# Softmax sums of half the heads moved from two engines to accumulating DMAs

**Profiler page.** How to read it: one execution, slowest core, us unless ns; L and a number is a source line. 1 busy time by engine, 2 the same in 40 slices (tenths; PEclk the granted TensorE clock), 3 DMA queues, 4 the chain that set the end, 5 groups by cost and what they waited for, 6 DMA issues and landing times. The chain is left out here.

```text
span 4013.4 us, 40186 instructions
## 1 busy us (share of the span) xinstructions
PE 3450.9 (86%) x13616; PEld 2022.4 (50%) x13616; DVE 2596.3 (65%) x2238; ACT 1416.7 (35%) x1487; POOL 1634.7 (41%) x685
## 2 busy tenths in 40 slices
PE   5889889899899889889899896999999699387876
PEld 2444444444444444444444443777777588265654
DVE  2766856766766866866866853677777533466766
ACT  1352442352352352352452442222222121244443
POOL 1553553453453453553553562333333200234335
PEclk8999999999999999999999997999999799598988
DMA  2111111211211211111111111000000200201000
GB/s 82 43 43 47 49 43 43 53 43 43 53 43 43 53 43 43 53 43 45 51 43 48 37 43 43 11 31 31 21 21 32 97 3 1 111 21 39 24 31 32
DMA packets 50076, 168.34 MB, mean 42 GB/s; under 512 B 9056, under 2 KB 10080, under 8 KB 49632
## 3 DMA queue, kind: packets, MB, share of 16 engines
q1 hardware_dynamic: 47712, 157.56, 12.7%
q0 software_dynamic: 2176, 8.39, 0.5%
HBM read 48.21 MB, written 33.55 MB: 20 GB/s over the span
## 5 line engine op out<-in xcount | busy, mean ns | idle before, releaser
L1021 DVE TENSOR_REDUCE l_mcol<-l_slot 128x1 f32<-128x1024 f32 x640 | 765.5, 1219 | 380.1 <-PE l_slot L722 368.9
L497 POOL TENSOR_TENSOR l_sums<-l_sums,l_probs 128x1024 f32<-128x1024 f32 x320 | 845.0, 2641 | 177.2 <-ACT l_probs L582 156.2
L722 PE MATMUL l_slot<-l_stack 96*128 96x512 f32 (+2 forms) x2304 | 776.2, 458 | 110.8 <-DVE l_mcol L1021 45.2
L582 ACT ACTIVATE l_probs<-l_slot 128x1024 f32<-128x1024 f32 x640 | 637.5, 1024 | 615.3 <-PE l_slot L722 302.6
L722 PEld LDWEIGHTS l_slot<-l_stack 96*128 96x128 f32 (+2 forms) x2304 | 412.2, 200 | 562.1 <-ACT l_probs L582 216.3
L817 PE MATMUL l_out<-l_probs,l_v 128*32 128x512 f32 x2048 | 282.2, 627 | 0.0
L858 PE MATMUL l_out<-l_probs,l_v 128*128 128x512 f32 x512 | 249.0, 612 | 28.9 <-ACT l_probs L582 28.9
L497 POOL TENSOR_TENSOR l_sums<-l_probs 128x1024 f32<-128x1024 f32 x64 | 152.4, 2381 | 275.0 <-ACT l_probs L582 264.8
L849 PE MATMUL l_slot<-l_stack 128*128 128x512 f32 x768 | 259.5, 446 | 0.0
L1035 DVE TENSOR_TENSOR l_sums<-l_sums,l_probs 128x1024 f32<-128x1024 f32 x96 | 231.0, 2406 | 2.2 <-POOL l_sums L497 2.2
L504 POOL TENSOR_TENSOR l_qm_km<-l_qm_km,l_combined 128x1024 fp32r<-128x1024 f32 x32 | 75.4, 2355 | 340.2 <-ACT l_combined L629 340.2
(11 more groups left out here) (274 smaller groups left out, 6071.5 us busy)
## 6 DMA issues: line engine op xcount, KB each, us to landing
l_stack<-l_probs SPq DMA_DIRECT2D x384, 128.0 KB, 2.6
l_x<-x SPq DMA_DIRECT2D x32, 1024.0 KB, 4.9
l_stack<-l_combined SPq DMA_DIRECT2D x16, 1024.0 KB, 6.5
l_stack<-l_qm_km SPq DMA_DIRECT2D x16, 1024.0 KB, 8.0
l_combined<-x SPq DMA_DIRECT2D x8, 1024.0 KB, 5.9
x<-l_qm_km SPq DMA_DIRECT2D x8, 1024.0 KB, 4.0
x<-l_res SPq DMA_DIRECT2D x8, 1024.0 KB, 4.0
x<-l_x SPq DMA_DIRECT2D x8, 1024.0 KB, 4.1
```

The source lines that it names most:

```text
L497: pool.tensor_tensor(dst, dst if t > 1 else pr[:, tile_at[hd, 0] % RING], pr[:, tile_at[hd, t] % RING], ALU.add)\
L582: act.activation(pr[:, e % RING], slots.tile(f"s_{hd}_{t}")[:], ACT.Exp, scale=scale).then_inc(exped.sem, 1)
L722: mm = pe.matmul(out, l, r[:, h * HALF:(h + 1) * HALF], start=i == 0, stop=i == len(left) - 1)
L1021: dve.tensor_reduce(mcol[:, i, t:t + 1], slots.tile(job)[:], AX.X, ALU.max).then_inc(slots.free_sem(job), 1)
```

**Timings so far.**

- time, median of 3 runs: 4012.71 us (4006.64 to 4013.43)
- the profiled execution: its time, its span: 4015.09 us, 4013.4 us
- TensorE matmuls busy: 3450.9 us, 86%
- VectorE busy: 2596.3 us, 65%
- ScalarE busy: 1416.7 us, 35%
- GpSimd busy: 1634.7 us, 41%
- VectorE's additions of exponentials (L1035), without the first of each head: 96 of 2406 ns, 231.0 us
- GpSimd's additions of exponentials (L497), without the first of each head: 320 of 2641 ns, 845.0 us
- bytes moved by DMA: 168.34 MB, mean 42 GB/s

**Computes.**

```python
def _L0_conv_ref(x, ...):
    ...
    qh = split_heads(sh @ wq.T)
    kh = split_heads(enc @ wk.T)
    vh = split_heads(enc @ wv.T)
    scores = jnp.einsum('bhqd,bhkd->bhqk', qh, kh) / math.sqrt(hd)
    probs = jax.nn.softmax(scores, axis=-1)
    standard_out = jnp.einsum('bhqk,bhkd->bhqd', probs, vh)
    ...
    for wqm, wkm, wvm in ((wq0, wk0, wv0), (wq1, wk1, wv1)):
        ...
        parts.append(jnp.einsum('bqk,bkd->bqd', jax.nn.softmax(sc, axis=-1), vm))
```

**Change tried.** Heads three and four of each group are no longer added by GpSimd and VectorE. For each group the sync engine starts their sums with one plain DMA of two tiles (the exponentials of `t` = 0, 1 MB) from the ring into `acc`. For each `t` from 1 to 6 GpSimd issues one accumulating DMA of 1 MB, after its own additions of heads one and two of that `t`; it waits for the one before to have landed. ScalarE's write to a place of the ring waits for the DMA that reads it, and `group_den` waits for the last one of its group.

```diff
-    POOL_TILES = 6
-
-    def by_pool(hd, t):
-        return hd in bigs or any(hd in group[0:2] or (hd == group[2] and t < POOL_TILES) for group in heads)
+    def by_dma(hd):
+        return any(hd in group[HG // 2:] for group in heads)
...
+    DMA_ADDS = NT - 2
...
+            def begin_sums(n, g):
+
+                sp.wait_ge(exped.sem, exped.at(n, tile_at[heads[g][HG - 1], 0] + 1))
+                sp.sem_inc(beginning.sem, 1)
+                if g:
+                    slots.wait_full(sp, n, "den_g0")
+                else:
+                    sp.wait_ge(vecs.sem, vecs.done(n, "msh1"))
+                first = tile_at[heads[g][HG // 2], 0] % RING
+                sp.dma_start(acc[:, HG // 2:HG], pr[:, first:first + HG // 2]).then_inc(sums_begun.sem, 16)
...
-                for hd in moved_rows[:-BIG]:
+                for hd in heads[0][:-1]:
+                    row(n, hd)
+                begin_sums(n, 0)
+                for hd in heads[1][:-1]:
                     row(n, hd)
                 move_big(n)
+                begin_sums(n, 1)
...
+            def raise_sums(n, g, t):
+
+                pool.wait_ge(exped.sem, exped.at(n, tile_at[heads[g][HG - 1], t] + 1))
+                if t > 1:
+                    pool.wait_ge(sums_raised.sem, sums_raised.at(n, 16 * (g * DMA_ADDS + t - 1)))
+                else:
+                    pool.wait_ge(sums_begun.sem, sums_begun.at(n, 16 * (g + 1)))
+                pool.sem_inc(raising.sem, 1)
+                first = tile_at[heads[g][HG // 2], t] % RING
+                pool.dma_start(acc[:, HG // 2:HG], pr[:, first:first + HG // 2], accum_op=ALU.add).then_inc(sums_raised.sem, 16)
...
-                    for j in range(HG):
-                        if (heads[g][j], t) in adds[0]:
+                    if 0 < t < NT - 1:
+                        for j in range(HG // 2):
                             add(n, heads[g][j], t, acc[:, j])
+                        raise_sums(n, g, t)
...
+                    elif by_dma(before[0]):
+                        g = before[0] in heads[1]
+                        if before[1]:
+                            act.wait_ge(sums_raised.sem, sums_raised.at(n, 16 * (g * DMA_ADDS + before[1])))
+                        else:
+                            act.wait_ge(sums_begun.sem, sums_begun.at(n, 16 * (g + 1)))
...
-                for e in range(2):
-                    last = [tile for tile in adds[e] if tile[0] in heads[g]][-1]
-                    pe.wait_ge(added[e].sem, added[e].at(n, added_at[last]))
+                pe.wait_ge(added.sem, added.at(n, added_at[heads[g][HG // 2 - 1], NT - 2]))
+                pe.wait_ge(sums_raised.sem, sums_raised.at(n, 16 * (g + 1) * DMA_ADDS))
...
-            def group_add(n, g, j, t):
-
-                hd = heads[g][j]
-                if (hd, t) not in adds[1]:
-                    return
...
-                dve.tensor_tensor(acc[:, j], acc[:, j] if t > 1 else pr[:, tile_at[hd, 0] % RING], pr[:, tile_at[hd, t] % RING], ALU.add)\
-                   .then_inc(added[1].sem, 1)
```

More of the change, by code:

```diff
@@ L231, in layer0 @@
     ROW_BIG1 = 4
-    POOL_TILES = 6
-    def by_pool(hd, t):
-        return hd in bigs or any(hd in group[0:2] or (hd == group[2] and t < POOL_TILES) for group in heads)
+    def by_dma(hd):
+        return any(hd in group[HG // 2:] for group in heads)
     def summed_by_pe(hd, t):
         return hd not in bigs and t == NT - 1
-    added_by = {tile: 0 if by_pool(*tile) else 1 for tile in tiles}
-    adds = [[tile for tile in tiles if tile[1] and added_by[tile] == e and not summed_by_pe(*tile)] for e in range(2)]
-    added_at = {(hd, t): adds[added_by[hd, t]].index((hd, max(t, 1))) + 1 for hd, t in tiles if not summed_by_pe(hd, t)}
+    adds = [(hd, t) for hd, t in tiles if t and not by_dma(hd) and not summed_by_pe(hd, t)]
+    added_at = {(hd, t): adds.index((hd, max(t, 1))) + 1 for hd, t in tiles if not by_dma(hd) and not summed_by_pe(hd, t)}
+    DMA_ADDS = NT - 2
     front = ["stat_pre", "stat_norm", "c1", "c2", "c3", "q0", "k0", "q1", "v0", "v1"]
@@ L374, in layer0 @@
         pv_done = sig("pv_done", (G + BIG) * NT)
-        added = [sig("added_pool", len(adds[0])), sig("added_vector", len(adds[1]))]
+        added = sig("added", len(adds))
+        sums_begun = sig("sums_begun", G * 16)
+        sums_raised = sig("sums_raised", G * DMA_ADDS * 16)
+        beginning = sig("sums_beginning", G)
+        raising = sig("sums_raising", G * DMA_ADDS)
         inverted = sig("inverted", G + BIG)
@@ L495, in add @@
                 if k > 1:
-                    pool.wait_ge(added[0].sem, added[0].at(n, k - 1))
+                    pool.wait_ge(added.sem, added.at(n, k - 1))
                 pool.tensor_tensor(dst, dst if t > 1 else pr[:, tile_at[hd, 0] % RING], pr[:, tile_at[hd, t] % RING], ALU.add)\
-                    .then_inc(added[0].sem, 1)
+                    .then_inc(added.sem, 1)
+            def raise_sums(n, g, t):
[7 more added lines that the diff above has]
+                pool.dma_start(acc[:, HG // 2:HG], pr[:, first:first + HG // 2], accum_op=ALU.add).then_inc(sums_raised.sem, 16)
             def split(n, job):
@@ L523, in entry @@
                     if follows and (b, t) == (0, 3):
-                        pool.wait_ge(added[0].sem, added[0].at(n, added_at[bigs[b], t]))
+                        pool.wait_ge(added.sem, added.at(n, added_at[bigs[b], t]))
                         borders(n + 1)
@@ L527, in entry @@
                 if follows:
-                    pool.wait_ge(added[0].sem, added[0].at(n, len(adds[0])))
+                    pool.wait_ge(added.sem, added.at(n, len(adds)))
                     ones_in_stack(n + 1)
@@ L578, in exp @@
                         slots.wait_full(act, n, f"den_g{before[0] in heads[1]:d}")
-                    else:
-                        taken = added[added_by[before]]
-                        act.wait_ge(taken.sem, taken.at(n, added_at[before]))
+                    elif by_dma(before[0]):
[4 more added lines that the diff above has]
+                            act.wait_ge(sums_begun.sem, sums_begun.at(n, 16 * (g + 1)))
+                    else:
+                        act.wait_ge(added.sem, added.at(n, added_at[before]))
                 act.activation(pr[:, e % RING], slots.tile(f"s_{hd}_{t}")[:], ACT.Exp, scale=scale).then_inc(exped.sem, 1)
@@ L861, in big_den @@
             def big_den(n, b):
-                pe.wait_ge(added[0].sem, added[0].at(n, added_at[bigs[b], NT - 1]))
+                pe.wait_ge(added.sem, added.at(n, added_at[bigs[b], NT - 1]))
                 linear(n, f"den_{bigs[b]}", [ones[:]], [acc[:, b]])
@@ L1066, in entry @@
                             maximum(n, bigs[i // NT], G * HG + i // NT, i % NT)
[L1067 to L1071, removed]
                 if follows:
```

**Forecast.** GpSimd's additions were taken to pace each group, then the DMA chain: 58 us against 49, 9 us more, some 2 hidden, 7 lost twice a turn, 8 x 14 = 112 us, giving 4120 us, range 3975 to 4320.

**Effect.** The edit hardly moved the run time (+0.33%).

| | before | after |
|---|---|---|
| time, median of 9 runs | 4011.35 us (4003.87 to 4014.23) | 4024.42 us (4017.14 to 4028.75) |
| span of the profiled execution | 4013.4 us | 4024.0 us |

The ratio is 1.0033, with a 95% interval of 1.0023 to 1.0044: the change costs 13 us.

A forecast was written before the change was run, and what follows sets the result against it.

The forecast's parts named there:

- Today's sums end some 49 us after them: In each group before the change: the sums end some 49 us after the first exponentials, which end about 2 us before GpSimd's first addition.
- The 58 us: In each group after the change: 7 + 6 x 8.5 = 58 us from the first exponentials to the end of the DMA chain.
- A link of 8 to 9 us: One accumulating DMA of 1 MB with GpSimd's issue and the hand-over: 8 to 9 us, each issued after the one before landed.
- VectorE's freed time gives no more back while this chain paces: In both groups, VectorE's 14 dropped additions a turn win nothing; 7 us are lost twice a turn, 8 x 14 = 112 us.
- GpSimd's additions are the chain that paces a group: In both groups before the change: 17 GpSimd additions without a gap, 46 and 47 us for six key tiles, set the pace.
- The beginning, 7 us: At the start of each group's chain: 7 us for the beginning, one plain DMA of 1 MB, priced from the traces' plain copies.
- The other side: A faster kernel through a link of 6 us: waits shrink some 6 us a turn, about 3965 us; chance of faster 0.28.
- break-even: The link length at which the DMA chain neither wins nor loses time: about 7 us.

**Why the prediction was wrong.**

**The main cause.** The change costs 13 us because in group 1, the second group of four heads, the chain of accumulating DMAs ends later than the additions that it replaced: 58.3 us after the first key tile's exponentials, where VectorE's last addition ended 53.5 us after them. The DMAs follow each other at 7.5 us at best, 7.8 on average, beside key tiles that take 5.2 us when nothing holds them, and the first one starts late, behind large copies. Group 0 became shorter, 60.4 instead of 63.9 us a turn, as VectorE's additions no longer stand between its maxima, and gives most of the loss back. ScalarE waits for these DMAs there, 19.1 us in the turn that was read, and TensorE behind it, and the group takes 66.0 instead of 61.4 us. With the accumulating DMAs cut to half their bytes, all else in place, they landed in 5.0 instead of 7.0 us, group 1 went to 55.1 us a turn, and the kernel took 3930.59 instead of 4024.42 us. With the DMAs kept in group 1 alone, and group 0 summed as before, the kernel took 4031.07 us, 18 over before; with the DMAs in group 0 alone 3979.98 us, 33 under.

**"Today's sums end some 49 us after them."** The prediction set the new chain, 58 us from a group's first exponentials to the complete sums, against 49 us in the kernel before. The direction, slower, was forecast and came; the size, 112 us, did not, and 4024 us lies inside the range but far from 4120. The 58 us were close: 55.0 us in group 0 and 58.3 in group 1. The term that was mis-sized is the 49. It was read off GpSimd's additions alone, from 2 us before their start to their end. VectorE's own additions to the sums ended later, at 815.62 us in group 0 where GpSimd's ended at 807.95, and in group 1 the first exponentials ended 5.5 us before GpSimd's first addition, and not 2. So the sums before were complete after 55.6 and 53.5 us, and the chain of DMAs came 0.6 us earlier than that in group 0 and 4.8 us later in group 1, where the prediction had 9 us in both.

**A link of 8 to 9 us.** The sum took 8.5 us for one accumulating DMA with its issue and the hand-over, from plain copies of 1 MB that landed in 6.5 and 8.0 us. Those copies were in each other's way; alone a plain copy of 1 MB lands in 5.0 to 5.1 us, an accumulating one in 7.0 us. A link measured 7.5 us at best and 7.9 on average, as 22 of the 80 took 8.2 to 9.8 us. The trace tells what stood beside the long ones: in every accumulating DMA that took 7.8 us or more to land, a packet of 16 KB of the queue that the profile calls instruction was under way on the core's DMA engines at the same time. With the DMAs in group 1 alone the nine with such a packet took 7.6 to 9.2 us and the other 39 at most 7.1. No run took these packets away, so that they cause the delay is not shown. The link was forecast somewhat too long and the chain's start in group 1 too short, so that the 58 us came out right for group 1 partly by luck.

**"VectorE's freed time gives no more back while this chain paces."** This is the step that failed in kind. The sum charged both groups with the same loss, 7 us. In group 0 the chain does not pace: key tiles take 7.3 us there, since TensorE has the maxima of group 1 to compute as well, and the six DMAs, though each but the first was issued right behind the one before and the last 5.5 us after its exponentials, stay within what the ring of two steps absorbs: ScalarE waited 1.1 us for them. So VectorE's freed time did come back, and group 0 became 3.5 us a turn shorter. The kernel before with VectorE's additions of group 0 left out (but for one) took 3979.83 us, the same as with the DMAs in group 0 alone (3979.98 us): the win there is VectorE's additions gone. They stood between the maxima for which TensorE waits; its weight loads waited 9.9 us for them in group 0 before, 1.7 us with the additions left out and 3.1 us after the change. The prediction had read that wait (13.6 us a turn) and then given it away.

**"GpSimd's additions are the chain that paces a group."** The waits agree for group 1, where ScalarE waited for them 11.6 us in the turn that was read, though VectorE's last addition ended 1.2 us after GpSimd's there too; no run left VectorE's additions out in group 1. In group 0 they ran without a gap too, but leaving VectorE's out, with all 17 kept on GpSimd, made the group 3.6 us shorter. The engine without a gap was not the one that set the pace; GpSimd's additions were themselves slowed beside VectorE's, and shrank from 45.9 us to 42.5 us (7.30 + 35.16).

**The beginning, 7 us.** The plain copy that begins a chain was shorter alone, 5.1 us. In group 1 of the changed kernel it took 10.5 us in the turn that was read, since the last accumulating DMA of group 0 and four copies of 1 MB for the big heads stand ahead of it. The prediction did not look at what else uses the DMA engines at that moment. Cutting these copies to a quarter took 18 us from the changed kernel (4006.32 us) and nothing from the kernel before (4011.28 us), and the sums of group 1 were complete after 56.4 instead of 58.3 us. The kernels with the DMAs in one group alone, 33 us faster and 18 us slower, add up to 15 us less than before, and the whole change measured 13 us more; of these 28 us some 10 stay unexplained, no more than the noise of these runs allows.

**The other side.** The prediction named a faster link as the way to a faster kernel and put break-even at 7 us. The run with half the bytes bears out that the kernel is on the fast side when a DMA lands in 5 us; no run tells where between that and 7 us the break-even lies. The nearer way was to see that one group of the two stood on that side with the link as it is.

**What to carry to other kernels.**

A chain that replaces another is to be compared with the pace of each stage in which it runs, not with one mean: links of 7.5 us and more were hidden in a stage of 7.3 us a key tile, where the buffers absorbed the rest, and cost time in one of 5.2. The time to beat is the end of the last piece of the old work, on whichever engine that is: here GpSimd was the busier one, and VectorE ended last. Work taken from an engine pays where it stood between results that the bottleneck waits for, even if another engine there has no gap. Before moving work to DMA, list which large copies are under way when its first and last pieces go out; a landing time read where several copies overlap is not that of one alone.

**What the runs showed of the hardware.**

- An accumulating DMA keeps the engines busy twice as long as a copy. Where it was alone they moved 207 GB/s at a busy share of 1.02 (837.09 to 841.09 us with DMAs in group 1 alone), and with plain copies 409 GB/s at 1.03. The Trainium skill, "Collectives: The Full Stack", section "The bandwidth ceiling: the fold count and why AG ≠ RS ≠ AR", says of a reduce-scatter, half as fast as an all-gather, that the DMA's add is slower because it needs two source reads where a copy needs one; the factor of two here agrees.
- Cut from 1 MB to 512 KB, an accumulating DMA landed in 5.0 instead of 7.0 us. Its issue on GpSimd took 0.88 us at 1 MB and 1.20 us at 512 KB: cut in width, it has two runs of 2 KB in each partition instead of one of 8 KB.
- VectorE's addition of two tiles of 128 x 1024 took 3.11 us at 794.40 us, while GpSimd added, and 1.22 us at 814.40 us, when GpSimd was idle. In the whole kernel before, the 89 beside an addition of GpSimd took 2.7 us in the median, the 23 others 1.2; GpSimd's own took 3.15 us beside VectorE's and 2.38 without. The maxima, that read PSUM, took 1.22 us either way. The Trainium skill, "SBUF — State Buffer", section "Who interferes with whom", says that a VectorE instruction with two SBUF inputs contends with a GpSimd instruction that reads SBUF, and that a reduction does not; this trace agrees on both. The Trainium skill says in the same section too that DMA never contends with a compute engine: with DMA at 71 instead of 42 GB/s over the span, ScalarE's exponentials took 1022 ns after and 1024 ns before, which agrees.
- The accumulating DMAs that landed late had instruction traffic beside them; that it delayed them is not shown. In the changed kernel 24 of the 96 accumulating DMAs had a packet of 16 KB of the instruction queue moved beside them and landed in 7.1 to 9.2 us, 8.2 in the median; the 64 that had neither this nor the copies for the big heads beside them took 6.9 to 7.7 us. The queue's whole traffic is one row of the page, 104 packets in 4024 us:

```profile
q8 instruction: 104, 1.70, 0.2%
```
